# TensorE weighs the values last in each step, behind both shifts, with the softmax sums in another PSUM bank

**Trace summary.** The page is one execution under the profiler, slowest core; times in us unless marked ns, Lnnn a source line. Parts: engine busy times, 40 slices in busy tenths (PEclk is TensorE's granted clock), DMA queues, the critical chain, the costliest instruction groups (busy, mean ns, idle before and its releaser), DMA issues.

```text
span 528.6 us, 21348 instructions
## 1 busy us (share of the span) xinstructions
PE 503.4 (95%) x8178; PEld 424.1 (80%) x8178; DVE 430.3 (81%) x1255; ACT 318.1 (60%) x713; POOL 372.8 (71%) x828
## 2 busy tenths in 40 slices
PE   7999999999999999999999999999989889999994
PEld 3578787788878888888888888887878789999994
DVE  7888889988888888887888676778787888888883
ACT  3544465556556556556656556644578877777772
POOL 6467887777676877877787686776646547677575
PEclk8999999999999999999999999999999999999999
DMA  6935041021220202112021110200051223323110
GB/s 163 228 104 148 28 127 51 13 66 32 68 58 27 66 25 78 31 55 66 26 60 34 57 52 21 71 14 13 21 137 43 79 63 103 94 62 111 57 44 25
DMA packets 53427, 34.66 MB, mean 66 GB/s; under 512 B 6002, under 2 KB 50750, under 8 KB 53328
## 3 DMA queue, kind: packets, MB, share of 16 engines
q1 hardware_dynamic: 48432, 24.72, 17.6%
q0 software_dynamic: 4320, 8.53, 4.6%
q10 hardware_dynamic: 576, 0.05, 0.1%
HBM read 24.16 MB, written 9.59 MB: 64 GB/s over the span
## 4 chain that ended last, share of the span: by engine, by line
PE 73%; DVE 15%; POOL 4%; issue 4%; DMA 2%; ACT 2%; SPq 0%; POOLq 0%; ACTq 0%; DVEq 0%
PE PS L1255 13%; PE PS L1223 8%; PE PS L1206 8%; PE PS L1236 8%; PE PS L1193 5%; PE PS L1460 5%; PE PS L1464 5%; PE PS L1282 4%; PE PS L1448 3%; PE PS L1441 3%; DVE nm L644 3%; DVE rinv L652 2%; PE PS L1214 2%; PE PS L1430 1%; PE PS L1187 1%
## 5 line engine op out<-in xcount | busy, mean ns | idle before, releaser
L1027 ACT ACTIVATE shared<-PS 104x768 f32<-104x768 f32 x128 | 103.6, 809 | 68.6 <-PE PS L1236 68.4
L644 DVE TENSOR_REDUCE nm<-PS 128x8 f32<-128x616 f32 x128 | 101.9, 796 | 28.8 <-PE PS L1206 21.1
L1223 PE MATMUL PS<-xT,kbd 32*104 32x128 f32 x1536 | 115.8, 282 | 0.0
L1206 PE MATMUL PS<-kbd,xT 32*128 32x308 f32 x512 | 100.8, 470 | 0.0
L536 POOL DMA_INDIRECT out<-res,tin x71 | 73.1, 1030 | 36.7 <-issue 32.1
L1223 PEld LDWEIGHTS PS<-xT,kbd 32*104 32x104 f32 x1536 | 89.1, 164 | 0.1
L500 POOL DMA_INDIRECT rows<-X,pos_i x64 | 66.4, 1037 | 21.5 <-issue 8.4
L652 DVE RECIPROCAL rinv<-PS 128x128 f32<-128x128 f32 x64 | 61.2, 957 | 19.8 <-PE PS L1255 18.9
L1236 PEld LDWEIGHTS PS<-moving,pairsel 128*104 128x104 bf16 x768 | 55.8, 127 | 14.9 <-issue 12.3
L1236 PE MATMUL PS<-moving,pairsel 128*104 128x128 bf16 x768 | 66.4, 222 | 0.0
L1193 PE MATMUL PS<-maskneg,identb 128*128 128x308 bf16 x256 | 54.5, 295 | 2.4 <-DVE nm L644 2.2
(11 more groups left out here) (224 smaller groups left out, 1049.3 us busy)
## 6 DMA issues: line engine op xcount, KB each, us to landing
ctxq<-in_ctx SPq DMA_DIRECT2D x32, 154.0 KB
tin<-rows SPq DMA_DIRECT2D x71, 66.0 KB, 1.9
X<-in_x SPq DMA_DIRECT2D x7, 512.0 KB, 6.9
ctxp<-in_ctx SPq DMA_DIRECT2D x16, 154.0 KB
ctxq<-in_ctx SPq DMA_DIRECT2D x16, 104.0 KB
ctxq<-in_ctx SPq DMA_DIRECT2D x16, 102.0 KB
out<-res,tin POOLq DMA_INDIRECT x71, 2.3
w2n<-in_ew SPq DMA_DIRECT2D x1, 1024.0 KB, 5.7
```

What stands on the lines that cost most here:

```text
L644: nc.vector.tensor_reduce(nm[:, b % 2, 2 * u * GH:2 * (u + 1) * GH].rearrange("p (g i) -> p g i", g=2), PS[:, 0:2, 0:GK].rearrange("p g (i ...
L1027: nc.scalar.activation(PT[:, b % 2, 2 * u:2 * u + 2, :], PS[0:CR, 2 + 2 * u:4 + 2 * u, 0:CH * P], ACT.Exp, scale=float(1.0 / np.sqrt(HD))) ...
L1206: ins = nc.tensor.matmul(PS[:, v, 0:GK].rearrange("p (i k) -> p i k", k=SK), xT[r, q % 2, j * P:(j + 1) * P], kbd[r, q % 2, j, :, 0:SK], s ...
L1223: nc.tensor.matmul(PS[0:CR, 2 + g, c * P:(c + 1) * P], kbd[r, q % 2, j].rearrange("p i k -> p (i k)")[:, c * CR:(c + 1) * CR], xT[r, q % 2 ...
```

**Timings so far.**

- time, median (range) of 3 runs: 531.26 us (529.88 to 531.81)
- profiled execution: 530.39 us, span in the trace 528.6 us
- busy: PE / PEld / DVE / ACT / POOL: 503.4 / 424.1 / 430.3 / 318.1 / 372.8 us
- chain that ended last, by engine: PE 73%, DVE 15%, POOL 4%, issue 4%, DMA 2%, ACT 2%
- PE idle from 30 to 400 us (windows summed): 8.9 us of 370
- granted clock: 0.995 over the span, 1.00 from 30 us on
- `RECIPROCAL` of the sums, DVE: 64 of them, mean 957 ns

**Task.**

```python
# 64 batches, x: 128 queries x 128; ctx: 77 keys x 128; 16 heads of 8
product = einsum('bqhd,bkhd->bhqk', q, k)          # scores
product = where(mask == 0, -1e20, product) / sqrt(8)
score = softmax(product, axis=-1)                  # exp, sums over keys
out = einsum('bhqv,bvhd->bqhd', score, v) @ Wo.T + bo
x = x + tanh(g_xattn) * out
# then layernorm, a router over 8 experts (top 1), and the experts' and a
# shared two-layer network on every token
```

**Modification.** In a step, `shift(t-1, 1)` moves ahead of `put_mask(t, 1)`, `shift(t-1, 0)` stands right behind the pair scores it completes, and `weigh(t-2)` comes last. `weigh` is parted into sums and values with a semaphore each. The sums mostly go to bank 6 (bank 7 where bank 6 is taken), and the reciprocal waits for the sums alone; the multiplication still waits for the values. ScalarE does `exps(t-1, 0)` at the end of its step instead of at the start of the next, and `copy_lgT` moves one step earlier.

```diff
@@ VectorE, normalise
-                bank = 7 if b < B - 1 else LAST_SUMS
+                dve.wait_ge(sums_done, b + 1)
+                if bank_of_sums(b) == bank_of_values(b):
+                    dve.wait_ge(pv_done, b + 1)
+                nc.vector.reciprocal(rinv[:], PS[:, bank_of_sums(b), P:2 * P]).then_inc(rinv_done, 1)
+                dve.wait_ge(rinv_done, b + 1)
                 dve.wait_ge(pv_done, b + 1)
-                nc.vector.reciprocal(rinv[:], PS[:, bank, P:2 * P]).then_inc(rinv_done, 1)
-                dve.wait_ge(rinv_done, b + 1)
                 ge(dve, proj_done, b)
@@ ScalarE, step
-                if j == 0 and q >= 3:
-                    copy_lgT(q - 3)
-                if t >= 2:
-                    exps(t - 2, 0)
                 if 1 <= t < B + 1:
                     copy_max(t - 1)
 ...
+                if j == 3 and 2 <= q < NQ:
+                    copy_lgT(q - 2)
+                if 1 <= t < B:
+                    exps(t - 1, 0)
@@ TensorE, weigh: sums() and values(), each with its own waits
+                    if bank == 6:
+                        misc_free(b + 2)
+                        if b + 2 in WT_EARLY:
+                            pe.wait_ge(wT_copied, WT_EARLY[b + 2] + 1)
+                        ge(pe, rinv_done, b)
 ...
+                    ins.then_inc(sums_done, 1)
@@ TensorE, misc
                     misc_free(b - 1)
+                    ge(pe, rinv_done, b - 2)
@@ TensorE, step
                 misc(t)
+                if 1 <= t < B + 1:
+                    shift(t - 1, 1)
                 if t < B:
                     put_mask(t, 1)
-                if 1 <= t < B + 1:
-                    shift(t - 1, 1)
 ...
-                if t == B:
+                if 1 <= t < B + 1:
                     shift(t - 1, 0)
-                if 2 <= t < B + 2:
-                    weigh(t - 2)
                 if t < B and t % QB == 3 and t >= 2 * QB:
                     logits_by_expert(t // QB - 2)
-                if 1 <= t < B:
-                    shift(t - 1, 0)
+                if 2 <= t < B + 2:
+                    weigh(t - 2, logits_first=t < B and t % QB == 3 and t >= 2 * QB)
```

More of the change, by code:

```diff
@@ L239, in build @@
         shifted, exp_done = sem("shifted"), sem("exp_done")
-        pv_done, o_ready, proj_done, x1_done = sem("pv_done"), sem("o_ready"), sem("proj_done"), sem("x1_done")
+        sums_done, pv_done, o_ready, proj_done, x1_done = sem("sums_done"), sem("pv_done"), sem("o_ready"), sem("proj_done"), sem("x1_done")
         bias_added = sem("bias_added")
@@ L270, in build, with bank_of_sums, bank_of_values @@
         WT_EARLY = {B - 6: 5, B - 4: 6, B - 3: 7, B - 2: 8}
+        def bank_of_sums(b):
+            if b == B - 1:
+                return LAST_SUMS
+            return 7 if b + 2 in WT_LATE or b == B - 2 else 6
+        def bank_of_values(b):
+            return 7 if b < B - 1 else LAST_SUMS
         @block.sync
@@ L648, in normalise @@
             def normalise(b):
-                bank = 7 if b < B - 1 else LAST_SUMS
+                dve.wait_ge(sums_done, b + 1)
[3 more added lines that the diff above has]
+                dve.wait_ge(rinv_done, b + 1)
                 dve.wait_ge(pv_done, b + 1)
-                nc.vector.reciprocal(rinv[:], PS[:, bank, P:2 * P]).then_inc(rinv_done, 1)
-                dve.wait_ge(rinv_done, b + 1)
                 ge(dve, proj_done, b)
-                nc.vector.tensor_tensor(oT[:], PS[:, bank, 0:P], rinv[:], ALU.mult).then_inc(o_ready, 1)
+                nc.vector.tensor_tensor(oT[:], PS[:, bank_of_values(b), 0:P], rinv[:], ALU.mult).then_inc(o_ready, 1)
             def residual(b):
@@ L1026, in exps @@
                 ge(act, pv_done, b - 1)
+                ge(act, sums_done, b - 1)
                 nc.scalar.activation(PT[:, b % 2, 2 * u:2 * u + 2, :], PS[0:CR, 2 + 2 * u:4 + 2 * u, 0:CH * P], ACT.Exp,
@@ L1239, in shift, with weigh, sums @@
                 ins.then_inc(shifted, 1)
[L1241 to L1252, removed]
+            def weigh(b, logits_first=False):
+                def sums():
+                    bank = bank_of_sums(b)
+                    if bank == 6:
[3 more added lines that the diff above has]
+                        ge(pe, rinv_done, b)
+                    elif bank == 7:
+                        ge(pe, o_ready, b)
+                        ge(pe, x1_done, b)
@@ L1253, in weigh @@
                     for c in range(CH):
                         for g in range(G):
-                            ins = nc.tensor.matmul(PS[g * GR:(g + 1) * GR, bank, col:col + P], w[:, c, :] if col else w[:, c, g, :],
+                            ins = nc.tensor.matmul(PS[g * GR:(g + 1) * GR, bank, P:2 * P], own[:, c, :],
                                                    PT[:, b % 2, g, c * P:(c + 1) * P], start=c == 0, stop=c == CH - 1,
                                                    tile_position=(0, g * GR))
-                ins.then_inc(pv_done, 1)
+                    ins.then_inc(sums_done, 1)
@@ new lines, in values @@
+                def values():
+                    pe.wait_ge(vm_ready, b + 1)
+                    if b == 0:
+                        pe.wait_ge(wvo_copied, 1)
+                    if b < B - 1:
+                        ge(pe, o_ready, b)
+                        ge(pe, x1_done, b)
+                    for c in range(CH):
+                        for g in range(G):
+                            ins = nc.tensor.matmul(PS[g * GR:(g + 1) * GR, bank_of_values(b), 0:P], vm[:, b % 2, c, g, :],
+                                                   PT[:, b % 2, g, c * P:(c + 1) * P], start=c == 0, stop=c == CH - 1,
+                                                   tile_position=(0, g * GR))
+                    ins.then_inc(pv_done, 1)
@@ L1260, in rank_rows @@
+                pe.wait_ge(exp_done, 2 * b + 2)
+                if logits_first:
+                    values()
+                    sums()
+                else:
+                    sums()
+                    values()
             def rank_rows(q, bank):
```

**After the run.** New time over old: 1.014, so slower.

The kernel after takes 539.96 us (median, 538.65 to 540.13) and the kernel before 531.53 us beside it (529.88 to 532.99): 8.4 us between the medians. The ratio of the runs is put at 1.014, 95% interval 1.0112 to 1.0168, which is 5.9 to 8.9 us slower. The forecast was 535.0. The profiled execution took 540.07 us, with a span of 537.2 us against 528.6.

What follows compares the result with a forecast made beforehand. TensorE alone was taken to set the pace in most attention steps. From 531.3 us, +6.5 for passages and -2.8 for waits taken back gave 535.0 us, range 527.5 to 540.0.

Steps and rivals of the forecast that it cites:

- The passage: In some 50 steps bound by TensorE, a third passage from tiles to the whole array costs 0.13 us: +6.5 us.
- The waits taken back: TensorE's waits in attention: exponentials start 1.45 us earlier, the reciprocal some 0.25, taking back 2 to 3 us (-2.8).
- The strongest rival, 527 us: In attention, passages cost nothing more and earlier exponentials and reciprocals halve TensorE's 8.9 us idle: about 527 us (faster: 0.24).

**Why the prediction was right in its sign and too small.**

I forecast 3.7 us more (6.5 us for passages, less 2.8 us of waits taken back: 535.0 us). The kernel became 8.4 us slower (539.96 against 531.53 us).

**The main cause.** TensorE's queue became longer without any new work. It passes between tiles (scores, pair scores, weighing) and the whole array (masks, shifts, maxima, projection). With the weighing behind both shifts a step has one more stretch on the whole array between two on tiles. Such a passage costs 0.11 us here: a step of 5.49 us became 5.60, with the mask behind the weighing at 0.37 us instead of 0.26 and no wait for another engine in it. That is 5.3 us of the 6.0 us that the attention steps lost in the profiled executions. Three runs show that the passage is the cause. With the one shift put back behind the weighing and all else of the change kept, the ordinary step was 5.49 us again and the kernel took 534.3 us against 531.8 for the kernel before. And one small matmul added to the kernel before cost 0.06 us inside whole-array work (533.3 us in all) and 0.16 us between two stretches on tiles (538.6 us).

**The passage, right in kind and sized a little too large.** I forecast 0.13 us in some 50 steps, 6.5 us, from the two prices of the same six shift matmuls (0.47 and 0.34 us). Measured: 0.11 us in 48 periods, 5.3 us. The Trainium skill, "TensorEngine Tiling (Array Packing)", section "Key Properties", says that a change of tiling mode, not just of tile, drains TensorE; the trace agrees in so far as the weight loads stand idle for 0.20 us ahead of the mask's first when it comes behind the weighing, and don't when it comes behind a shift. I had read the cost as a weight load that can't be hidden; no run here tells that from a drain of the engine.

**The waits taken back, the step that failed.** I took off 2.8 us for reciprocals and exponentials that start earlier, and looked only at waits that could go. The trace has three terms there. Fourteen of the 62 periods between the starts of successive steps, most in stretches where VectorE sets the pace, stayed or got shorter: -1.4 us. The earlier starts needn't be the reason: with nothing but a matmul added to the kernel before, between the pair scores and the weighing, nine such periods gave 1.2 us as well. The exponentials' head start had next to nothing to buy, since TensorE's waits for them came to 0.2 us between 30 and 400 us in the kernel before; ScalarE just waits elsewhere (108 us for the transposed maxima, 30 before). And a new wait came in: in the steps that also make the router's logits the sums come last, and in five steps with late weight transposes they share the values' bank, so there the reciprocal starts only when the weighing, now the last thing in the step, is over. Its 0.97 us and the multiplication's 0.30 no longer fit before the projection, and TensorE waits 0.16 us. In 16 periods that is 2.3 us more (4.1 less 16 times 0.11). I had said that the reciprocal would be some 0.25 us earlier, which held only where the sums come first. So this term was -2.8 in the forecast and about +0.9 in the trace (2.3 less 1.4), which is 3.7 us of the miss; the passages, at 5.3 instead of 6.5, took 1.2 us back.

**The order has a second price, mostly bought back.** With nothing but that shift moved ahead of the weighing in the kernel before, the late reciprocal hit nearly every step: 5.76 us instead of 5.49, 543.5 us in all. The weighing parted into sums and values takes 0.16 us of that 0.27 away where the sums come first. So the parted weighing repairs a cost that the change's own order makes.

**The strongest rival, 527 us,** needed the passage to be free and half of TensorE's idle time in attention to go. The passage isn't free, and from 30 to 378 us TensorE is idle for 5.4 us against 5.9 before. Its waits for the normalised output between 30 and 400 us stayed (2.8 us in 5 places against 3.6 before, and 7.5 us against 5.3 for the weight load).

**The rest.** In the profiled executions, 8.6 us apart in span, the steps account for 6.0 us, what follows them for 0.6 and the start for 2.0. Over all executions the spans differ by 7.1 us (medians 537.25 and, of 19 executions, 530.1); in two of the four executions after, 1.1 us more lay outside the span than in the others. The start of the profiled execution was 2 us late at half the clock; since the program there hardly differs, and two of three other kernels with the old start showed the same, I count it as chance, but it wasn't tested by itself.

**What to carry to other kernels.**

Where TensorE is never idle, its order is a cost by itself: count the passages between tiles and the whole array in one period, price one from two rows of the same instructions behind different neighbours, and put tile work beside tile work. Before moving a producer to the end of a step, lay out the chain to its consumer in the next one (here 0.97 + 0.30 us of VectorE), for every variant of the step, not the commonest. Waits can only be won back up to what TensorE was idle; ScalarE, which got its input early, just waited elsewhere.

**What the runs showed that I had not expected.**

The same small matmul cost 0.06 or 0.16 us by its neighbours alone. TensorE counts as busy all the same, so neither the page nor the waits of its matmuls show it. The waits of its weight loads show only a part: behind the weighing they are put down to "issue", 12.1 us ahead of the shift and 2.8 ahead of the mask before, 0.4 and 11.5 after (30 to 400 us), so their sum didn't rise although a passage came in. The passage behind the pair scores doesn't stand there; only the pieces of the chain tell it (0.47 us for the shift instead of 0.34).

The Trainium skill, "TensorE: Matmul & The Clock Gate", section "The mechanism", lets a weight load go ahead of running matmuls when it targets other row groups or the background weight buffer, and its list of what overlaps names only other row groups. In this trace the loads of the shift also went ahead under whole-array matmuls that use the same rows: in the timeline of before they start at 254.15, while the mask's matmuls run from 254.01 to 254.44. So the narrower wording doesn't hold between two whole-array matmuls here.

Ten executions of the kernel with the matmul inside whole-array work fell in two groups, 532.5 to 533.4 us and 535.0 to 536.4. I did not find out whether the start is what parts them.
